# Layer 0 attention: GpSimd makes the shift parts and divides the output, ScalarE copies the turned tiles

### Which function is being tuned?

```
def _L0_attn_ref(x, Wq, Wk, Wv, Wo):
    b, t, _ = x.shape
    h, d = (HEADS, ATT)          # 16, 8
    scale = d ** (-0.25)
    q = (x @ Wq).reshape(b, t, h, d) * scale
    k = (x @ Wk).reshape(b, t, h, d) * scale
    v = (x @ Wv).reshape(b, t, h, d)
    dot = jnp.einsum('bqhd,bkhd->bhqk', q, k)
    dot = jnp.where(causal[None, None], dot, -jnp.inf)
    attn = jax.nn.softmax(dot, axis=-1)
    out = jnp.einsum('bhqk,bkhd->bqhd', attn, v).reshape(b, t, h * d)
    return out @ Wo

xn = _layernorm(x, axis=-1)
x = x + _L0_attn_ref(xn, ...) + _L0_ffn_ref(xn, ...)
```

### Which lines change?

VectorE keeps the row maxima, the joining of the late maxima, and one reciprocal for a whole unit. GpSimd splits the maxima (now positive, against rows of minus one in the keys), and multiplies the output by the reciprocals, from an SBUF tile `turned` with two slots. ScalarE copies the turned output and the turned shift out of PSUM, each after the exponentials of the step behind the turn. The banks' waits count chunks alone; a bank in which a turn stands is held until ScalarE's copy. The scatters are issued five to a unit from the second unit on, and the clears for the second layer at every second unit of the later half.

```diff
+            turned = sb("turned", [P, 2, BLK, GH, HD + 1], F32, c)
+            one_over = sb("one_over", [P, 2, BLK, GH], F32, c)
             masked = sb("masked", [P, 3, TILE], BF16, c)
             unit_in = [sem(f"unit_in{g}", c) for g in range(GROUPS)]
...
 
-            TWO_ONES = 0x3F803F80
...
+                        pool.memset(ks[g][rows].bitcast(U32), MINUS_ONES).then_inc(rows_set, 1)
 
...
@@ -781,16 +781,34 @@
             class Uses:
 
 
-                def __init__(self, n):
-                    self.n, self.local = n, FIRST_USES % 3
-                def take(self):
-                    n, bank = self.n, BANKS[(self.n if isinstance(self.n, int) else self.local) % 3]
-                    self.n, self.local = self.n + 1, self.local + 1
-                    return n, bank
-            def uses_of(b, g, has_last=True, missing=0):
-                return Uses(b * (GROUPS * USES) + g * USES + FIRST_USES + (not has_last) - missing)
+                def __init__(self, place, chunk, held):
+                    self.place, self.chunk, self.held = place, chunk, dict(held)
+                def bank(self):
+                    return BANKS[self.place % 3]
+                def take_chunk(self):
+                    bank = self.bank()
+                    self.place, self.chunk = self.place + 1, self.chunk + 1
+                    self.held[bank] = (bank_free, self.chunk)
+                    return bank
+                def take_turn(self, sem=None, count=None):
+                    bank = self.bank()
+                    self.place = self.place + 1
+                    self.held[bank] = (sem, count)
+                    return bank
+            def first_uses():
+                return Uses(1, 0, {})
+            def uses_of(b, g, has_last=True, missing=0, held=None):
+                place = FIRST_USES + (not has_last)
+                chunk = b * (GROUPS * NC) + g * NC + NC + HALFC - missing
+                if held is None:
+                    held = {BANKS[(place - k) % 3]: (bank_free, chunk - k + 1) for k in (1, 2, 3)}
+                return Uses(place, chunk, held)
...
@@ -830,21 +848,53 @@
 
             @block.gpsimd
             def _(pool):
-                def unit_done(b, g):
-                    pool.wait_ge(pv_done, b * (GROUPS * NS) + (g + 1) * NS + 2)
+                steps = Count(pool, shift_steps)
+                def make_shift(b, g):
+                    u = b * GROUPS + g
+                    m = maxima[:, g % 2].rearrange("x p a q -> x p (a q)")
+                    pool.wait_ge(max_set, u + 1)
+                    if u > 0:
+                        pool.wait_ge(shift_turned, u)
+                    steps.mark(pool.tensor_copy(shift[:, :, 0], m))
+                    steps.settle()
+                    steps.mark(pool.tensor_tensor(shift_rest[:], m, shift[:, :, 0], ALU.subtract))
+                    steps.settle()
+                    steps.mark(pool.tensor_copy(shift[:, :, 1], shift_rest[:]))
+                    steps.settle()
+                    pool.tensor_tensor(shift[:, :, 2], shift_rest[:], shift[:, :, 1], ALU.subtract)\
+                        .then_inc(shift_ready, 1)
+                def divide_output(b, g):
+                    u = b * GROUPS + g
+                    dst = ATT[:, b * BLK:(b + 1) * BLK, g * 32:(g + 1) * 32].rearrange("p q (h d) -> p q h d", h=GH)
+                    pool.wait_ge(sums_set, u + 1)
+                    pool.tensor_tensor(dst, turned[:, u % 2, :, :, 0:HD],
+                                       one_over[:, u % 2].unsqueeze(3).to_broadcast([P, BLK, GH, HD]), ALU.mult)\
+                        .then_inc(o_divided, 1)
+                SCATTERS = 5
+                rows_left = [(k, n) for k in range(2) for n in range(NBLK)]
 
                 set_rows(pool, (2, 3))
-                pool.wait_ge(shift_in, 32)
-                for piece in range(CLEARS):
-                    clear_slots(pool, 0, piece)
-                scatter_rows(pool, 0, scattered, (0,))
-                unit_done(0, 0)
-                scatter_rows(pool, 0, scattered, (1,), range(NBLK // 2))
-                unit_done(0, 1)
-                scatter_rows(pool, 0, scattered, (1,), range(NBLK // 2, NBLK))
-                for b in range(BATCH):
-                    unit_done(min(b, BATCH - 2), GROUPS - 1)
-                    clear_slots(pool, 1, b)
+                pool.wait_ge(rows_set, 2 * GROUPS)
+                make_shift(0, 0)
+                for u in range(NU):
+                    b, g = u // GROUPS, u % GROUPS
+                    if u == 0:
+                        pool.wait_ge(shift_in, 32)
+                        for piece in range(CLEARS):
+                            clear_slots(pool, 0, piece)
+                    for k, n in rows_left[SCATTERS * (u - 1):SCATTERS * u] if u > 0 else ():
+                        scatter_rows(pool, 0, scattered, (k,), (n,))
+                    if u + 1 < NU:
+                        make_shift(*after(b, g, 1))
+                    if u > 0:
+                        divide_output(*before_unit(b, g))
+                    if u >= NU // 2 and u % 2 == 0:
+                        clear_slots(pool, 1, (u - NU // 2) // 2)
+                divide_output(BATCH - 1, GROUPS - 1)
+                assert SCATTERS * (NU - 1) >= len(rows_left)
                 pool.wait_ge(scattered, 16 * 2 * NBLK)
 
             @block.tensor
...
@@ -852,27 +902,33 @@
                 def loaded(b, g):
                     pe.wait_ge(unit_in[g], b * UNIT_LOADS + UNIT_LOADS)
 
+                def free_bank(uses):
+                    if uses.bank() in uses.held:
+                        pe.wait_ge(*uses.held[uses.bank()])
                 def first_pass(uses, b, g, lo, hi):
 
                     for i in range(lo, hi):
                         p, a, qb, kt, w = CHUNKS[i]
-                        n, bank = uses.take()
-                        pe.wait_ge(bank_free, n + 1)
+                        free_bank(uses)
+                        bank = uses.take_chunk()
                         rows = slice(p * HALF, p * HALF + ROWS)
                         pe.matmul(ps[:, bank, 0:w], qs[g][rows, a, qb * P:(qb + 1) * P],
                                   ks[g][rows, a, kt * TILE:kt * TILE + w], start=True, stop=True).then_inc(max_ready, 1)
 
                 def turn_shift(uses, b, g):
-                    n, bank = uses.take()
-                    pe.wait_ge(shift_ready, b * GROUPS + g + 1)
-                    pe.wait_ge(bank_free, n + 1)
+                    u = b * GROUPS + g
+                    pe.wait_ge(shift_ready, u + 1)
+                    free_bank(uses)
+                    bank = uses.take_turn(shift_out, u + 1)
                     pe.transpose(ps[0:3 * GH * BLK, bank, :].bitcast(BF16)[:, 0:P],
                                  shift[:].rearrange("x p c q -> x (p c q)"), identb[:]).then_inc(shift_turned, 1)
 
                 def turn_output(uses, b, g, qt):
-                    n, bank = uses.take()
-                    pe.wait_ge(o_out, b * (2 * GROUPS) + 2 * g + qt + 2)
-                    pe.wait_ge(bank_free, n + 1)
+                    use = b * (2 * GROUPS) + 2 * g + qt
+                    pe.wait_ge(o_out, use + 2)
+                    free_bank(uses)
+                    bank = uses.take_turn(o_taken, use + 1)
                     for j in range(4):
                         m = pe.transpose(ps[:, bank, j * P:(j + 1) * P], o_sb[:, j * P:(j + 1) * P], ident[:])
                     m.then_inc(o_turned, 1)
...
@@ -965,22 +1021,41 @@
                 with pe.Fori(0, BATCH - 1) as b:
                     for g in range(GROUPS):
                         unit(*after(b, g, 1))
+                held = None
                 for g in range(1, GROUPS):
-                    uses = unit(BATCH - 1, g, **ends[g])
+                    uses = unit(BATCH - 1, g, held=held, **ends[g])
+                    held = uses.held
...
             def _(act):
+                def take_turned(b, g, qt, bank):
+                    u = b * GROUPS + g
+                    act.wait_ge(o_turned, 2 * u + qt + 2)
+                    act.wait_ge(o_divided, u + 1)
+                    act.activation(turned[:, g % 2, 4 * qt:4 * qt + 4],
+                                   ps[:, bank, :].rearrange("p (q h c) -> p q h c", q=4, h=GH)[:, :, :, 0:HD + 1],
+                                   ACT.Copy).then_inc(o_taken, 1)
+                def take_shift(b, g, bank):
+                    u = b * GROUPS + g
+                    act.wait_ge(shift_turned, u + 1)
+                    if not isinstance(u, int) or u > 0:
+                        act.wait_ge(shift_in, u * 32)
+                    act.activation(shift_t[:], ps[0:3 * GH * BLK, bank, :].bitcast(BF16)[:, 0:P], ACT.Copy)\
+                        .then_inc(shift_out, 1)
...
@@ -992,25 +1067,40 @@
                                 .then_inc(exp_done, 1)
                         if s == 0 and has_last:
```

(121 more changed lines are left out.)

### Where does the old version spend its time?

How to read it: one execution, slowest core, us unless ns; L and a number is a source line. 1 busy time by engine, 2 the same in 40 slices (tenths; PEclk the granted TensorE clock), 3 DMA queues, 4 the chain that set the end, 5 groups by cost and what they waited for, 6 DMA issues and landing times. The chain is left out here.

```text
span 1377.6 us, 27559 instructions
## 1 busy us (share of the span) xinstructions
PE 1131.6 (82%) x8316; PEld 711.2 (52%) x8316; DVE 809.9 (59%) x2418; ACT 627.7 (46%) x984; POOL 419.3 (30%) x477
## 2 busy tenths in 40 slices
PE   4858899989998999986999993666788699998655
PEld 3534234434333444335888872444566588887222
DVE  3647899978997988804777762674544211111255
ACT  0631266666665666673444441223344355554211
POOL 3001167400000000004444435750376122221773
PEclk9867699999999999997999995687899899999667
DMA  3674633232221124003555542331121144553122
GB/s 94 224 257 130 182 101 93 67 90 55 59 84 41 41 45 123 3 2 108 146 145 149 149 127 70 104 97 46 54 83 48 51 139 142 157 154 105 48 71 65
DMA packets 158006, 136.08 MB, mean 99 GB/s; under 512 B 21365, under 2 KB 136154, under 8 KB 157914
## 3 DMA queue, kind: packets, MB, share of 16 engines
q1 hardware_dynamic: 145140, 105.53, 26.2%
q0 software_dynamic: 11264, 28.85, 7.2%
q10 hardware_dynamic: 1510, 0.49, 0.2%
HBM read 74.52 MB, written 49.28 MB: 90 GB/s over the span
## 5 line engine op out<-in xcount | busy, mean ns | idle before, releaser
L990 ACT ACTIVATE probs<-ps 128x1024 f32<-128x1024 f32 (+3 forms) x384 | 290.8, 813 | 194.9 <-PE ps L899 141.4
L1017 DVE CUSTOM_DVE_ANT_0 masked<-ps,strip_q 128x384 bf16<-128x384 f32 (+3 forms) x512 | 232.8, 485 | 31.2 <-PE ps L862 27.1
L862 PE MATMUL ps<-ks,qs 48*128 48x512 bf16 (+3 forms) x768 | 231.8, 350 | 15.7 <-DVE maxima L1017 6.6
L1020 DVE TENSOR_REDUCE maxima<-ps 128x1 f32<-128x512 f32 x256 | 176.2, 688 | 23.3 <-PE ps L862 20.5
L915 PE MATMUL ps<-probs,vs 128*32 128x256 f32 (+3 forms) x2048 | 179.4, 426 | 0.3 <-ACT o_sb L980 0.3
L653 POOL DMA_INDIRECT x_slots<-XN,slot_of x128 | 125.4, 980 | 122.7 <-POOLq L192 63.5
L862 PEld LDWEIGHTS ps<-ks,qs 48*128 48x128 bf16 x768 | 64.1, 94 | 186.1 <-DVE maxima L1020 56.6
L889 PE MATMUL ps<-qs,ks 51*128 51x512 bf16 (+3 forms) x768 | 149.9, 337 | 12.4 <-ACT probs L990 6.5
L665 POOL DMA_INDIRECT picked<-y_slots,slot_of x128 | 131.2, 1025 | 71.8 <-issue 36.0
L645 POOL DMA_DIRECT2D x_slots<-zeros x8 | 12.0, 1668 | 278.8 <-PE ps L915 134.3
L1794 ACT ACTIVATE hid<-ps,vec 128x512 f32<-128x512 f32 x92 | 63.0, 688 | 73.3 <-PE ps L1157 73.0
(11 more groups left out here) (235 smaller groups left out, 1909.2 us busy)
## 6 DMA issues: line engine op xcount, KB each, us to landing
x_slots<-zeros POOLq DMA_DIRECT2D x8, 1472.0 KB, 12.7
xs<-x_slots SPq DMA_DIRECT2D x46, 256.0 KB
y_slots<-y SPq DMA_DIRECT2D x46, 256.0 KB, 3.1
u<-in_L_ffn_w_dram SPq DMA_DIRECT2D x46, 256.0 KB, 3.1
w<-in_L_ffn_w_dram SPq DMA_DIRECT2D x69, 128.0 KB, 2.6
v_padded<-vpad SPq DMA_DIRECT2D x8, 1024.0 KB
vs<-v_padded SPq DMA_DIRECT2D x16, 512.0 KB
qk_parts<-parts SPq DMA_DIRECT2D x48, 128.0 KB
```

The source lines that it names most:

```text
L862: pe.matmul(ps[:, bank, 0:w], qs[g][rows, a, qb * P:(qb + 1) * P], ks[g][rows, a, kt * TILE:kt * TILE + w], start=True, stop=True).then_in ...
L990: act.activation(probs[:, s % 2, 2 * pair:2 * pair + 2, 0:w], ps[:, 2 + 2 * (k % 2):4 + 2 * (k % 2), 0:w], ACT.Exp)\
L1017: dve.tensor_tensor_reduce(masked[:, BANKS.index(bank), 0:w], ps[:, bank, 0:w], strip_q[:, TILE - w:], 1.0, NEG, ALU.add, ALU.max, accum_o ...
L1020: dve.tensor_reduce(dst, ps[:, bank, 0:w], AX.X, ALU.max).then_inc(bank_free, 1)
```

### How long did it take before?

| what | value |
| --- | --- |
| median of 3 runs | 1378.68 us (1377.7 to 1380.32) |
| the profiled execution, its span | 1379.39 us, 1377.6 us |
| TensorE, VectorE, ScalarE, GpSimd busy over the span | 82%, 59%, 46%, 30% |
| VectorE's copy of the turned shift, 96x128 (L1055) | 216 ns, one to a unit |
| ScalarE's copy of the output, 128x512 (L980) | 604 ns, two to a unit |
| a scatter on GpSimd (L653) | 976 ns, with 0.30 us before each |
| VectorE's idle time before the chunks' maxima in 150 to 650 us | 25.0 us (L1017), 23.3 us (L1020) |

### What happened to the run time?

Run time went up by 1.5%.

The changed kernel takes 1400.49 us (median of 4, 1396.86 to 1404.67), the kernel before 1379.5 us beside it: ratio 1.0154, 95% interval 1.012 to 1.0188. It is slower by 21 us. The profiled execution spans 1396.8 us.

What follows compares the result with a forecast made beforehand. VectorE was taken to set the pace. A net 3.7 us saved less 1.5 us given back is 2.2 us in each of 15 units, 33 us, less 1 us: 1347 us, range 1326 to 1370 us.

Steps and rivals of the forecast that it cites:

- a gain of 2.2 us in each unit: In each of 15 units: 3.7 us saved on VectorE less some 1.5 us given back, 33 us in all.
- the held bank: PSUM bank with a turn, held about 2 us for ScalarE's copy; TensorE may stand 0.5 us at each of three turns.
- The prediction's own way to slower: TensorE stops 2 us at each of three turns: 6 against 3.7 us in 16 units, 1415 us; slower by over 0.2%: 0.10.
- The gain was summed as 3.7 us a unit: Work and waits taken off VectorE in each unit, less one larger reciprocal of about 0.3 us: net 3.7 us.
- the wait of VectorE for the turned output: VectorE's wait in each unit, claimed removed: 30.2 / 32 x 2 = 1.9 us.
- VectorE sets the pace: In the loop's units VectorE was taken as the limit, busy 36.05 of 40 us, that is 26 of 28.8 us.
- the 0.21 us copy of the shift: Copy of the turned shift, taken off VectorE in each unit: claimed 0.2 us.
- unit 14: Unit with half of a unit's maxima beside it, 24.8 us; taken to show that TensorE can go faster.
- ScalarE's three copies: Copies added to ScalarE in each unit, about 0.9 us by estimate from 604 ns for 512 columns.
- GpSimd is off the path: GpSimd's parts and division were said to lie two steps ahead of their readers, off the path.

### Why was the prediction wrong?

Forecast were 1347 us and a gain of 2.2 us in each unit; measured were 1400.5 us and a loss of 1.18 us in each unit (28.69 to 29.87 us).

**The main cause** is the PSUM bank that a turned tile holds until ScalarE copies it behind both exponentials of the next step. TensorE's third chunk behind the turn wants that bank, and TensorE runs in order, so it stands, 1.64 us behind the output's turn (after step 5 of a unit's 12) and 1.22 us behind the shift's (after step 7); these are weight loads waiting for ScalarE's copies, once each in a unit. The dose shows it. With each copy one exponential sooner these waits are about 0.7 and 0.4 us, the unit 28.07 us and the kernel 1372.4 us; with the copies ahead of both exponentials there is no such wait, the unit is 27.76 us and the kernel 1368.4 us. With the copies on VectorE and all else as changed, GpSimd's work and the spread scatters among it, it is 27.76 us and 1372.3 us. So the place of the copies in ScalarE's order costs 2.1 us a unit, and the rest of the change gives 0.93 us.

**The prediction named the held bank, and mis-sized it.** It gave back 0.5 us at each of three turns, 1.5 us in a unit; the cost is 2.1 us, and all but 0.1 us of it at two turns. Behind step 1's turn the next exponentials are short (1.08 us for both), and the steps there grow by less than 0.1 us. The prediction's own way to slower, in which the held bank costs 6 us a unit against a gain of 3.7 us (1415 us; it put 0.10 on slower), is what happened, with both terms smaller.

**The gain was summed as 3.7 us a unit, and 0.93 us of it exists.** This is the larger miss: of the 3.4 us by which a unit came out wrong, 2.8 us are the gain's and 0.6 us the held bank's. The prediction said that not all of the gain would arrive, and took nothing off for it. Three steps failed.

First, the wait of VectorE for the turned output, 1.9 us a unit, was 30.2 us divided over 32 reciprocals. All 30.2 us lie in the last units, where VectorE has no chunks left (560 to 622 us of the kernel before), and none in the loop (425 to 541 us). The two windows' lines, the last units first:

```profile
L1026 DVE RECIPROCAL sums<-ps 128x16 f32<-128x16 f32 x5 | 1.3, 254 | 30.2 <-PE ps L877 30.2
```

```profile
L1026 DVE RECIPROCAL sums<-ps 128x16 f32<-128x16 f32 x8 | 2.0, 249 | 0.0
```

Second, "VectorE sets the pace" was read from its share, 36.05 of 40 us, for the whole unit. It holds at one place, behind step 5's chunks, and there in part. From the last read of these chunks' maxima to VectorE's next chunk it was 1.58 us in the kernel before, filled with division, late maxima and splitting; with ScalarE's copies ahead of the exponentials it is 0.48 us, and the unit is 0.93 us shorter. The ends of this stretch, before and then with the copies ahead:

```profile
377.95 0.08 DVE L1017 DVE_READ_ACCUMULATOR2_ANT late_maxima<- 128x1 f32 x1
...
379.53 0.68 DVE L1017 CUSTOM_DVE_ANT_0 masked<-ps,strip_q 128x512 bf16<-128x512 f32 x1
```

```profile
371.01 0.08 DVE L1111 DVE_READ_ACCUMULATOR2_ANT late_maxima<- 128x1 f32 x1
...
371.49 0.63 DVE L1111 CUSTOM_DVE_ANT_0 masked<-ps,strip_q 128x512 bf16<-128x512 f32 x1
```

With the copies on VectorE the stretch is 0.57 us, and the unit is the same 27.76 us. With 0.76 us of useless work put into it, in the kernel with the copies ahead, it is 1.23 us and the unit 28.33 us (1378.5 us). So the unit follows this stretch one for one from 1.23 to 1.58 us (28.33 to 28.69 us, in kernels that differ elsewhere too) and does not follow it at all from 0.48 to 0.57 us; by estimate from these four points the change lies near 0.66 us. With the same useless work behind step 1 the unit did not grow (27.76 us, 1371.7 us), and with the shift's copy back on VectorE neither. So taking the 0.21 us copy of the shift off VectorE was worth nothing. The same holds most likely for the 0.49 us of division behind step 1, which was not taken off by itself: there VectorE waits for TensorE anyway. Freed time there became idle time.

Third, unit 14, which takes 24.8 us in the kernel before, was read as a sign that TensorE can go faster once VectorE has less to do. But that unit has half of TensorE's own chunks as well. TensorE is busy for 22.32 us in it, against 27.27 us in a unit of the loop, and in the kernel with the copies ahead for 26.71 of 27.77 us, with VectorE at 24.61. Windows of before (a unit of the loop, unit 14), then of the kernel with the copies ahead; the columns are the window, its length, then busy us of TensorE, its weight loads, VectorE, ScalarE and GpSimd:

```profile
373.96:402.65 28.69, 27.27 (x299) 11.55 (x297) 25.84 (x91) 18.91 (x27) 1.48 (x1) 1.00 0.30 87
569.52:594.28 24.76, 22.32 (x278) 9.49 (x274) 14.18 (x52) 18.70 (x26) 0.00 (x0) 1.00 0.01 3
```

```profile
358.81:386.58 27.77, 26.71 (x297) 11.46 (x297) 24.61 (x85) 19.77 (x31) 6.47 (x10) 1.00 0.24 62
```

So unit 14 gives no measure of what a unit with all of its chunks can reach. What holds the unit at 27.76 us was not varied by itself.

The Trainium skill's page Perfetto Trace Analysis, section Identifying the Most-Contended Engine, says to take the engine of highest occupancy and optimize that first. By that rule VectorE was the engine, at 36.05 of 40 us against ScalarE's 25.52; TensorE the section judges not by its busy matmuls but by its share of peak FLOP/s and by its weight loads, here 16.17 of 40 us. This case's trace agrees with it only behind step 5, where a stretch of VectorE's that is 1.10 us shorter gave 0.93 us. Its section Optimization Strategy adds that the same gap repeated over a stretch can mean too little PSUM for the next tile. The trace agrees: the gap of 1.64 us on TensorE stands in every steady unit of the changed kernel. An earlier copy of the turned tile closed it without a further bank.

**What was right.** ScalarE's three copies take, as forecast, 0.9 us a unit (2 x 298 and 273 ns). GpSimd is off the path: its four parts are done 4.4 us ahead of the turn that reads them (390.29 and 394.70 us). The change acts in the attention alone: its end, by ScalarE's last copy of an output to SBUF, went from 617.71 to 637.18 us, by 19.5 us, where the two profiled executions differ by 19.2 us.

**Where those 19.5 us lie.** About 15 us are 1.18 us in each of 13 units, and 1 us is lost in the last three together. The rest goes with TensorE's clock. In the first unit TensorE waits for 1.70 us for the held bank, is busy for only 3.25 of the 5 us around this wait, and its granted clock then falls from 1.00 to 0.50, that is from 2.4 to 1.2 GHz. Windows of the kernel before, then of after; the third last column is the clock:

```profile
170.00:175.00 5.00, 4.18 (x38) 1.32 (x30) 4.53 (x20) 2.98 (x4) 0.00 (x0) 1.00 0.78 242
175.00:180.00 5.00, 4.96 (x50) 1.75 (x50) 4.57 (x17) 2.97 (x4) 2.85 (x3) 1.00 0.08 26
180.00:185.00 5.00, 5.00 (x73) 2.15 (x65) 4.49 (x16) 3.03 (x5) 3.78 (x5) 1.00 0.19 61
```

```profile
170.00:175.00 5.00, 3.25 (x33) 1.26 (x33) 3.35 (x14) 2.12 (x3) 0.91 (x4) 1.00 0.59 191
175.00:180.00 5.00, 5.00 (x37) 1.52 (x36) 3.40 (x11) 2.13 (x3) 3.43 (x4) 0.59 0.09 32
180.00:185.00 5.00, 5.00 (x41) 1.77 (x37) 3.06 (x8) 2.10 (x4) 1.66 (x2) 0.50 0.12 39
```

From the first copy of an output to the second that unit takes 25.04 us, where later units take 21.58 us: 3.5 us more. In unit 12 the same stretch is 22.90 us, 1.3 us more, at a clock of 0.66 in 552 to 556 us. The first unit's copy of its first half came 1.2 us sooner than before, which takes a little off. In the traces of the five kernels whose banks came free sooner both stretches are within 0.3 us of those of their steady units, so the falls go with the waits. The kernel before shows such a fall too, behind the stop where the loop turns: TensorE busy for 2.25 us in 420 to 425 us, then a clock of 0.51 in 425 to 430 us. The clock was not varied by itself, and there is one trace of each kernel.

### What carries over to other kernels?

When the copy that frees a PSUM bank moves to another engine, ask what stands ahead of it in that engine's own order, and which instruction of TensorE wants the bank first: the copy's 0.3 us is not the cost, the two exponentials ahead of it are. Moved ahead of the exponentials, into time in which ScalarE waited anyway, the same copies gave a kernel 0.8% faster than before instead of 1.5% slower. Value relief of a busy engine place by place: split idle time by stage before dividing it by a count, and count only what stands where others wait for that engine.

### What did the runs show that was not expected?

Work of 0.76 us on VectorE, which is busy for 24.6 of the 27.8 us of a unit in the kernel to which it was added, cost 0.57 us a unit at one place and 0.00 at another, four steps away. And a wait of TensorE of under 2 us, at the start of the attention, was followed by 10 us at a granted clock of 0.59 and 0.50 with a loss of 3.5 us, while a wait of the same length in the steady units left the clock at 1.00 (380 to 420 us).
